# Degree products of a graph layer: the last two tiles of counts summed on VectorE, and the products moved into the second tile of neighbours

### What is the reference?

```python
msg = h[dst] @ W_neigh.T + b_neigh
neigh = jax.ops.segment_sum(msg, src, num_segments=n)
deg = jax.ops.segment_sum(jnp.ones(src.shape, h.dtype), src, num_segments=n)
deg = jnp.maximum(deg, 1.0)
neigh = neigh / deg[:, None]
out = jax.nn.relu(h @ W_self.T + b_self + neigh)
x = h + out
...
```

### Which lines change?

VectorE adds the last two tiles of counts into a new vector, `sum_of_last`. TensorE makes ten degree products of it in place of twenty of the two tiles, so that there are two parts of the degrees and not three. All degree products stand behind the first five tiles of counts of `neighbours(1)`, ten of its twenty products, and no longer ahead of it.

```diff
-DEG_PARTS = 1 + TILES - SUMMED
+DEG_PARTS = 2
...
+        sum_of_last = sb("sum_of_last", [ROWS, N_NODES], f16)
...
-            def neighbours(i):
+            def neighbours(i, tiles=range(TILES)):
...
-                for b in range(TILES):
+                for b in tiles:
...
-                ins.then_inc(neigh_made, 1)
+                if tiles.stop == TILES:
+                    ins.then_inc(neigh_made, 1)
...
             neighbours(0)
-            pe.wait_ge(counts_summed, SUMMED - 1)
+            neighbours(1, range(0, 5))
+            pe.wait_ge(counts_summed, SUMMED)
             part_degrees(0, sum_of_counts[:, :])
-            for b in range(SUMMED, TILES):
-                pe.wait_ge(counts_in[b], 16)
-                part_degrees(1 + b - SUMMED, adj[:, b, :])
-            neighbours(1)
+            part_degrees(1, sum_of_last[:, :])
+            neighbours(1, range(5, TILES))
             neighbours(2)
...
+            def sum_last_counts():
+                for b in range(SUMMED, TILES):
+                    dve.wait_ge(counts_in[b], 16)
+                dve.tensor_tensor(sum_of_last[:, :], adj[:, SUMMED, :], adj[:, SUMMED + 1, :], ALU.add).then_inc(counts_summed, 1)
...
                     for b in (range(1, 6) if t == TILES - 2 else range(6, SUMMED)):
                         sum_counts(b)
+            sum_last_counts()
```

### What did one profiled run look like?

One profiled execution on the slowest core, in us unless ns is written; L12 is line 12 of the kernel. 1 busy time (PEld: TensorE's weight loads), 2 busy tenths in 40 slices (PEclk: granted clock), 3 DMA queues, 4 the chain that ended last, 5 costly groups with the idle time before them and its releaser, 6 DMA issues.

```text
span 196.7 us, 3401 instructions
## 1 busy us (share of the span) xinstructions
PE 182.4 (93%) x1187; PEld 122.1 (62%) x1187; DVE 160.2 (81%) x428; ACT 83.9 (43%) x168; POOL 48.1 (24%) x88
## 2 busy tenths in 40 slices
PE   5999999898998999499999999899999999998980
PEld 3955665565665656247657666677676676674930
DVE  4589999999999999978723775797688589988882
ACT  3283353445543334305310344273277257478610
POOL 3380444042151409500000242211130311250000
PEclk9999999999999999759999999999999999999997
DMA  4936991435435525522530000000010110103033
GB/s 159 385 93 142 356 300 33 94 69 117 90 64 126 118 56 109 111 71 49 116 81 0 0 2 3 0 0 3 0 52 0 50 57 2 52 5 104 3 104 104
DMA packets 21564, 16.13 MB, mean 82 GB/s; under 512 B 15383, under 2 KB 16145, under 8 KB 21546
## 3 DMA queue, kind: packets, MB, share of 16 engines
q1 hardware_dynamic: 21414, 15.66, 30.1%
q0 software_dynamic: 96, 0.23, 0.4%
q10 hardware_dynamic: 36, 0.01, 0.0%
HBM read 10.02 MB, written 5.86 MB: 81 GB/s over the span
## 4 chain that ended last, share of the span: by engine, by line
DVE 42%; PE 40%; issue 6%; POOL 5%; ACT 4%; DVEq 1%; POOLq 0%; ACTq 0%
DVE hot_col L884 9%; DVE hot_row L884 9%; PE p_A L531 7%; PE p_G L674 3%; PE p_G L675 3%; DVE stats L801 3%; DVE hT L798 3%; DVE h_all L795 2%; PE p_R L531 2%; DVE g_lo L798 2%; PE p_S L674 2%; PE p_S L675 2%; POOL rstd L371 2%; PE p_D L531 2%; PE p_S L611 2%
## 5 line engine op out<-in xcount | busy, mean ns | idle before, releaser
L884 DVE TENSOR_TENSOR hot_row<-places,key_col 128x480 f16<-128x480 f16 x55 | 26.9, 489 | 1.9 <-PE p_A L569 1.9
L884 DVE TENSOR_TENSOR hot_col<-places,key_col 128x504 f16<-128x504 f16 x55 | 26.9, 490 | 0.0
L370 POOL TENSOR_SCALAR ve<-squares 125x1 f32<-125x1 f32 x20 | 5.2, 260 | 75.2 <-ACT wn_hi L461 56.9
L552 PE MATMUL p_G<-wn_hi,hT 128*125 128x512 f16 x40 | 16.8, 419 | 3.1 <-DVE hT L798 3.1
L674 PE MATMUL p_G<-g_hi,adj 125*125 125x512 f16 x50 | 19.1, 382 | 0.0
L674 PE MATMUL p_S<-g_hi,adj 125*125 125x512 f16 x50 | 19.0, 380 | 0.0
L675 PE MATMUL p_G<-g_lo,adj 125*125 125x512 f16 x50 | 19.0, 379 | 0.0
L675 PE MATMUL p_S<-g_lo,adj 125*125 125x512 f16 x50 | 19.0, 379 | 0.0
L569 PE MATMUL p_A<-hot_col,hot_row 128*120 128x125 f16 x220 | 16.5, 223 | 1.6 <-DVE hot_col L884 1.4
L569 PEld LDWEIGHTS p_A<-hot_col,hot_row 128*120 128x120 f16 x220 | 13.9, 133 | 5.6 <-issue 3.7
L428 ACT ACTIVATE g_hi<-p_G 125x512 f16<-125x512 f32 x10 | 6.0, 597 | 26.5 <-PE p_G L558 26.5
(11 more groups left out here) (157 smaller groups left out, 426.0 us busy)
## 6 DMA issues: line engine op xcount, KB each, us to landing
counts<-count_stage SPq DMA_DIRECT2D x27, 117.2 KB, 3.8
adj<-counts SPq DMA_DIRECT2D x10, 312.5 KB, 3.7
x_all<-in_x SPq DMA_DIRECT2D x10, 256.0 KB, 7.1
result<-s_all SPq DMA_DIRECT2D x10, 224.0 KB
wn_raw<-in_w_neigh_t SPq DMA_DIRECT2D x4, 256.0 KB, 3.8
ws_raw<-in_w_self_t SPq DMA_DIRECT2D x4, 256.0 KB, 5.2
w_raw<-in_w_t SPq DMA_DIRECT2D x2, 512.0 KB, 7.9
result<-s_all SPq DMA_DIRECT2D x10, 26.0 KB
```

The costliest lines, as they stand in the source:

```text
L552: pe.matmul(to, hT_hi[:, t % 2, k, :], w_hi[:, k, :], start=(k == 0), stop=False)
L884: ins = dve.tensor_tensor(hot[:, q, :, :].rearrange("p c (r t) -> p c r t", t=2), places[:, 0:n].rearrange("p (r t) -> p r t", t=2).unsque ...
```

### What were the times without the change?

| | before |
|---|---|
| time, median of 3 runs (lowest to highest) | 198.79 us (198.58 to 198.85) |
| profiled execution: time; span | 198.75 us; 196.7 us |
| TensorE (PE) busy | 182.4 us, 93% of the span |
| VectorE (DVE) busy | 160.2 us, 81% |
| ScalarE (ACT) busy | 83.9 us, 43% |
| GpSimd (POOL) busy | 48.1 us, 24% |
| chain that ended last, by engine | DVE 42%, PE 40%, issue 6%, POOL 5%, ACT 4% |

### What was expected?

VectorE and what hangs on it were taken to bound the kernel where the change acts; 2.2 us of products put ahead less 0.57 us saved gives 1.6 us later, so 200.35 us, range 199.5 to 201.2 us.

### What happened to the run time?

Change in run time: +0.96%.

| | before | after |
|---|---|---|
| time, median of 7 runs each (lowest to highest) | 198.01 us (197.58 to 198.85) | 199.91 us (199.37 to 200.46) |
| profiled execution: time; span | 198.75 us; 196.7 us | 199.46 us; 197.3 us |
| TensorE busy | 182.4 us | 181.6 us |
| VectorE busy | 160.2 us | 161.0 us |

The change makes the kernel slower: ratio 1.0096, 95% interval 1.0061 to 1.0130, which is 1.9 us of 198.01 (1.2 to 2.6 us). The seven runs of before include the three that were known ahead of the prediction.

A forecast was written before the change was run, and what follows sets the result against it.

The forecast's parts named there:

- the place of the degree products: Ahead of the degree products: ten products of the second neighbour tile, 0.22 us each, delay VectorE's first use of the degrees.
- The sum of two terms: At the degrees: 2.2 us for ten products put ahead, less 0.57 us for ten degree products removed, 1.6 us later.
- The delay reaches the end whole: From degrees to routing products the chain has no TensorE piece; the 1.6 us reaches the end almost whole.
- the sum costs nothing: In VectorE's idle time: one sum takes 0.83 us, counts are in before 104.41 us, degree products start about 106.6 us.
- wait longer at the routing products: At the routing products: TensorE, with 0.57 us less work, arrives earlier and waits there longer.
- TensorE's next products behind the second tile wait for VectorE: After the second tile: TensorE ends it 0.57 us sooner, but its own next products wait for VectorE's results.
- The other side that the prediction named: From 106 us on TensorE is the true bound; only the ten removed products count, 198.2 us; faster by over 0.2%: 0.07.

### Why was the prediction right?

The prediction was 200.35 us, 1.6 us over the 198.79 us it started from. The measured difference is 1.9 us (1.2 to 2.6), at 199.91 us. That the time itself came within 0.44 us is in part luck: the median that the prediction started from lay 0.78 us above the median of all seven runs of before, the difference was forecast 0.3 us too small, and the two errors partly cancel.

Times in a trace are counted here from the first product of the first tile of neighbours, because the code ahead of it, the same in all kernels, took up to 1 us more or less from profile to profile.

**The main cause: the place of the degree products.** VectorE can do nothing of the second half before it has the degrees, and its first step there is a reduction that adds up the degree products. The prediction said that ten products of the second tile now come ahead of the degree products and that they delay VectorE by their whole time. That held. With the whole change VectorE's reduction of the degrees started 7.83 us after the first product of the first tile of neighbours, against 6.25 us before: 1.58 us later. With the thirty degree products moved but none saved it was 2.16 us later, and the kernel took 200.40 us against 198.09 us. With the saving but no move it was 0.52 us earlier (197.96 us, by the times alone not told from 198.09). With twenty degree products behind the whole second tile, and not behind half of it, it was 3.74 us later (201.44 us); the second tile is not cut in two there, so the cut is not the cost.

**The sum of two terms.** The prediction added 2.2 us for the ten products and took off 0.57 us for the ten degree products saved, 1.6 us in all. Each term was measured alone: 2.16 us and -0.52 us, together 1.64 us, and 1.58 us for both at once.

**The delay reaches the end whole.** The prediction said that the chain of waits between the degrees and the routing products, where it comes back to TensorE, has no TensorE piece, so that TensorE can't swallow the delay, though TensorE is almost always busy there. In all five kernels (before, the whole change and the three variants just named), with the reduction between 0.52 us earlier and 3.74 us later than before, 90.4 us were left from the reduction to the end of the span. The delay is carried one for one over this whole range.

**The added sum costs next to nothing.** The prediction said that the sum costs nothing, because it fits into VectorE's idle time. With the whole change it ended at 103.15 us and its reader started at 106.19 us, so there it cost nothing. In the kernel with the sum but no move, where its readers stand straight behind the first tile, it cost 0.05 us: TensorE's loading for the degree products waited 0.29 us for it, and the first ten of them took 0.74 us and not 0.69 as before. Even so 0.52 us were saved. The sum was therefore the part of the change that helps, and the move that came with it cost about four times what it saved.

**What was off.** The prediction said that TensorE, with less work, would wait longer at the routing products. It did, 1.0 us for 0.7 us, but most of the new wait came earlier: 1.6 us ahead of the turning of the first rows, which needs VectorE's norms. It made no difference to the time, since TensorE caught up before the routing products. The prediction also said that TensorE's next products behind the second tile wait for VectorE; the third tile's products did not, in either kernel, and the wait came one tile later, at that turning. The other side that the prediction named, a TensorE that is the true bound, so that the kernel gains the 0.57 us of the ten products removed, is ruled out by the reduction that came 1.58 us later with 90.4 us behind it as before, and by TensorE's own waits between 99 and 130 us, which rose from 0.7 to 2.6 us.

**What stays open.** The measured 1.9 us is 0.3 us over the 1.58 us of the traces. Its interval holds both. The first half, which is the same in both kernels, varies by about 1 us between the five profiles, and 17 runs of the kernel before range over 2.7 us, so the remainder was not traced to a cause.

The Trainium skill, in "Perfetto Trace Analysis", section "Identifying the Most-Contended Engine", says that the engine with the highest occupancy is to be optimized first, and that matmul busy time is not a good measure of how close TensorE is to its roofline. By busy time TensorE was the highest here, at 93% of the span against 81% for VectorE; the change took ten products off it, 0.57 us, and the kernel became slower. In this stage the order on the busiest engine mattered and not its load. How close TensorE came to its peak was not measured here.

### What carries over to other kernels?

When a short job on a busy engine releases an idle engine whose chain leads to the end, do the short job first: keeping the busy engine fed with other work costs the full time of that work, as 2.2 us of products ahead of 1.1 us of degree products did here. A change that has a saving and a reordering in it is worth taking apart. To tell effects of half a microsecond in a kernel that varies by a whole one, count from an event in the trace just ahead of the change, and check that the part behind it is as long as before.

### What did the runs show of the hardware?

The first half of the kernel, the same code in all five kernels, ended in the profiles at 99.11 to 100.09 us. Nearly all of the difference lies in TensorE's granted clock around 78 to 88 us: where it was 0.81 to 0.83 and then 0.50 to 0.51 in the two 5 us stretches there (three profiles), the first half ended at 100.02 to 100.09 us, and where it was 1.00 and 0.66 (two profiles), at 99.11 and 99.26 us. The windows of the kernel before (stretch, us, busy PE, PEld, DVE, ACT, POOL, PEclk, DMA, GB/s; PEclk is the granted clock, as a share of the full one):

```profile
78.00:83.00 5.00, 2.28 (x19) 1.52 (x19) 5.00 (x8) 1.77 (x3) 2.94 (x3) 0.82 0.40 91
83.00:88.00 5.00, 5.00 (x13) 2.43 (x11) 4.11 (x12) 0.00 (x0) 0.26 (x1) 0.50 0.37 88
```

And of the changed kernel:

```profile
78.00:83.00 5.00, 2.29 (x20) 1.58 (x20) 5.00 (x8) 1.77 (x3) 2.94 (x3) 1.00 0.42 90
83.00:88.00 5.00, 5.00 (x24) 2.74 (x22) 4.14 (x12) 0.53 (x1) 0.29 (x1) 0.66 0.36 89
```

In the first 5 us TensorE was busy for 2.3 us in both, and waited for VectorE in the rest. The clock then fell to its lower level, 1.2 GHz of 2.4: in the kernel before near the end of these 5 us and for all of the next 5, in the other for a part of the next 5 alone. At the lower level a product of 512 columns takes 0.43 us on the chain of waits, at the full one 0.22 us, as in the kernel before (start us, us, engine, output, line):

```profile
87.52 0.43 PE p_G L554
...
89.85 0.22 PE p_S L552
```

The Trainium skill's "TensorE: Matmul & The Clock Gate", section "What's actually happening", names these two levels and a clock gate that follows how busy TensorE has been; the rows agree, with a granted clock of 0.50 behind the stretch of waits and of 0.99 from 88 to 93 us, when TensorE had been busy throughout (kernel before).

The kernel with twenty degree products behind the whole second tile of neighbours showed a fall once more, in a place where the others did not. Its windows:

```profile
109.00:111.50 2.50, 0.76 (x6) 0.48 (x6) 1.89 (x5) 0.00 (x0) 0.00 (x0) 0.83 0.00 0
111.50:114.00 2.50, 2.50 (x8) 1.32 (x7) 1.34 (x5) 0.81 (x2) 0.74 (x2) 0.50 0.00 0
```

After the wait of 1.74 us for VectorE the products ran at 1.2 GHz until 114 us. In the changed kernel a wait of nearly the same length, 1.60 us from 113.4 us on, left the clock at its full level:

```profile
113.00:116.00 3.00, 1.40 (x9) 0.81 (x8) 2.06 (x5) 1.27 (x5) 2.12 (x4) 1.00 0.00 0
```

So such a wait does not always lower the clock, and the runs do not show what decides it. In the kernel where it fell, that cost nothing, because VectorE's chain led to the end: the 90.4 us behind the reduction stayed. So an order that starves TensorE can also slow the products that follow, and whether that shows in the time depends on what they hold up.
